# One tile of eight of a weighted scatter-add summed in PSUM instead of sent by indirect DMA, in a four-layer graph network on one Trainium2 core

## The chip, the cores and the metric

The program runs on one core of a Trainium2 chip. The metric is the device time of one execution in microseconds (us). Each kernel is a single launch; the engines are PE (matrix multiplies; PEld is its weight load), DVE (the vector engine), ACT, POOL (which also writes the descriptors of indirect DMAs) and SP (which only issues DMAs and reads registers).

## The reference

A stack of graph layers over 12,500 nodes with 32 channels and 212,500 edges that are sorted by `dst`. Every layer starts with a layer norm `h = norm(x)` and adds its result to `x`. Layer 0 is an edge tensor product summed by `dst`; layer 2 a mean over neighbours; layer 3 three spline convolutions. The layer that the change is about is layer 1:

```python
# layer 1 (cut to what matters)
sums = zeros(12500, 32).at[src].add(edge_weight[:, None] * h[dst])   # weighted scattering
x = x + sums @ L1_weight
```

The edges are sorted by `dst`, so the rows `h[dst]` of neighbouring edges lie close together in memory. The rows `src` to which the products are added are in no order, and an edge tile can name the same row twice.

## The kernel before, in words

**Stages.** `gnn_kernel` runs one stage after the other with a barrier of all engines between them: `stage_windows` (for each 1024 edges, the first node of a window of 128 nodes; also `iota_c` and `ident`), `stage_tiles` (edge lists turned so that an edge tile of 128 lies down the partitions), `stage_basis`, `stage_load`, a layer norm, `stage_tensor_product`, `stage_add_product`, a layer norm, `stage_scatter`, `stage_scattered_product`, and then layers 2 and 3.

**The scatter stage.** The 212,992 padded edges are 208 groups of J = 8 tiles of P = 128 edges. `stage_scatter` works a group at a time, unrolled four times (U = 4). All order between engines is written out by hand with semaphores. For each group:

- SP loads `ids`, `rel`, `val` (1024 entries each) and the window `win` of 128 table rows (lines 1570 to 1573).
- PE copies each tile's `src` and `rel` column along the free dimension with 16 small matmuls against `ident` (`spread_rows`, line 1707), picks the rows `h[dst]` with 8 matmuls (line 1721), and adds up, inside each tile, the products whose `src` is equal (line 1727, into `totals`).
- DVE compares (`pick`, `same`; lines 1668 and 1670), finds whether an equal `src` stands earlier in the tile (`before` = `same` times a triangle, line 1676; `later`, line 1679), and writes `row` (line 1689): the node for the last of equal edges, a spare row for the others. It then weights the picked rows (`msg`, line 1693).
- ACT copies `totals` to `acc` (line 1640).
- POOL sends the 8 tiles, one indirect DMA with `compute_op=ADD` for each (line 1624), in turn into four tables `sums_d[0..3]` in device memory. A DMA into a table waits until the last one into the same table has landed, so four are under way.

Two semaphores tie the stage to POOL. At `j == 3` of a group, once the DMA four before (the last of the group ahead) has landed, POOL's sequencer raises `flushed` (line 1623); DVE's `row` and ACT's `acc` of the next group wait for it. POOL's group waits for `rows_ready` and `kept`.

Ahead of the loop the four tables are set to zero by DMA from `zero` (line 1566), and POOL's first scatter waits for that. `stage_scattered_product` then loads the four tables, adds them up and multiplies by `L1_weight`.

Of the kernel before, what the change touches and what calls it, by code (L numbers as in the profile page):

```python
# [6 lines left out]
I32 = mybir.dt.int32  # L7
F16 = mybir.dt.float16
BF16 = mybir.dt.bfloat16
ALU = mybir.AluOpType  # L10
# [4 lines left out]
P = 128  # L15
J = 8
# [81 lines left out]
def stage_windows(nc, ctx, dst, dstrel_d, base_d, passes_d, iota_c, ident):  # L98


    m = Maker(nc, ctx)
    H = NG // 2
    dsti = m.sb("dsti", [H, 2 * GROUP], I32)
    dstf = m.sb("dstf", [H, 2 * GROUP])
    low = m.sb("low", [H, 2])
    high = m.sb("high", [H, 2])
    lowi = m.sb("lowi", [H, 2], I32)
    spani = m.sb("spani", [H, 2], I32)
    row = m.sb("row", [1, NG], I32)
    rowmax = m.sb("rowmax", [1, 1], I32)  # L110
    span_d = nc.dram_tensor("span_d", (NG,), I32).ap()
    loaded, made, stored, spanned, zeroed, kept = (m.sem(n) for n in (
        "win_loaded", "win_made", "win_stored", "win_spanned", "win_zeroed", "win_kept"))
    ready = m.sem("win_ready")
    with nc.Block() as block:
        @block.gpsimd
        def _(pool):
            pool.iota(iota_c[:, :], [[1, W]], base=0, channel_multiplier=0,
                      allow_small_or_imprecise_dtypes=True)
            pool.memset(ident[:, :], 0.0).then_inc(zeroed, 1)  # L120
            pool.wait_ge(zeroed, 1)
            pool.affine_select(out=ident[:, :], in_=ident[:, :], compare_op=ALU.not_equal, fill=1.0, base=0,
                               pattern=[[-1, P]], channel_multiplier=1)

        @block.sync
        def _(sp):
            sp.dma_start(dsti[:, :], dst.rearrange("(s e) -> s e", s=H)).then_inc(loaded, 16)
            sp.wait_ge(ready, 1)
            sp.dma_start(dstrel_d.rearrange("(s e) -> s e", s=H), dstf[:, :]).then_inc(stored, 16)
            sp.dma_start(base_d.rearrange("(s e) -> s e", s=H), lowi[:, :]).then_inc(stored, 16)  # L130
            sp.dma_start(span_d.rearrange("(s e) -> s e", s=H), spani[:, :]).then_inc(spanned, 16)
            sp.wait_ge(spanned, 16)
            sp.dma_start(row[:, :], span_d.rearrange("(a s) -> a s", a=1)).then_inc(spanned, 16)
            sp.wait_ge(ready, 2)
            sp.dma_start(passes_d.rearrange("(a s) -> a s", a=1), rowmax[:, :]).then_inc(kept, 16)
            sp.wait_ge(kept, 16)
            sp.wait_ge(stored, 32)

        @block.vector
        def _(dve):  # L140
            chain = Chain(dve, made)
            rel = dstf[:, :].rearrange("s (g e) -> s g e", g=2)
            dve.wait_ge(loaded, 16)
            chain.do(dve.tensor_copy(dstf[:, :], dsti[:, :]))
            dve.tensor_reduce(low[:, :], rel, AX_X, ALU.min).then_inc(made, 1)
            dve.tensor_reduce(high[:, :], rel, AX_X, ALU.max).then_inc(made, 1)
            chain.n += 2
            dve.wait_ge(made, chain.n)
            chain.do(dve.tensor_tensor(rel, rel, bc(low[:, :], [H, 2, GROUP], 2), ALU.subtract))
            chain.do(dve.tensor_copy(lowi[:, :], low[:, :]))  # L150
            chain.do(dve.tensor_tensor(spani[:, :], high[:, :], low[:, :], ALU.subtract))

            dve.tensor_scalar(spani[:, :], spani[:, :], W.bit_length() - 1, None,
# [2017 lines left out]
```

## Time and profile before

| what | value |
|---|---|
| median of 3 runs | 14101.92 us (14096.99 to 14105.12) |
| the profiled execution's own time | 14103.39 us |
| its span (first to last instruction) | 14101.6 us |
| mean granted clock of PE | 0.868 of full speed |
| PE busy | 10471.2 us, 74% of the span |
| POOL busy | 10091.6 us, 72% |
| ACT busy | 8119.4 us, 58% |
| DVE busy | 6938.9 us, 49% |

Busy shares are averages over stages that have different limits, so they do not say what a change of one stage is worth. Rows of a timeline give the start and the duration of an instruction in us; `[x <-y]` is the time that the engine stood idle before it, and what released it.

### The profile page before, as it was taken

To read this page: it belongs to the slowest core of one execution; us is meant where nothing else is said; L and a number is where in the kernel's file an instruction comes from. 1 tells how busy PE (TensorE), PEld (TensorE's weight loads), DVE (VectorE), ACT (ScalarE), POOL (GpSimd) and SP (SyncE) were. 2 spreads that over 40 slices of the span, in tenths; PEclk is the share of its full clock that TensorE was granted. 3 is DMA by queue.
4 is the path that set the end of the run, shared out by engine and by line. 5 is a ranking of instruction groups with operands and counts; after the bars stand their busy time and mean duration, and the time that the engine had idled before them with its cause. 6 is when DMAs were issued, how large, how long until landed. Compare 5 with 4: busy or idle time off the path is not lost. (4 is left out here: it accounts for less than half of the span.)

```text
span 14101.6 us, 308796 instructions
## 1 busy us (share of the span) xinstructions
PE 10471.2 (74%) x84193; PEld 7207.9 (51%) x84193; DVE 6938.9 (49%) x21031; ACT 8119.4 (58%) x30514; POOL 10091.6 (72%) x9413
## 2 busy tenths in 40 slices
PE   1888888777778777689996666666666666666666
PEld 0444444477777777678884333333333333333333
DVE  4888888743343433355553333334333334333333
ACT  3444444300000000077776888886888886988887
POOL 1666666488888888677774777775777775777775
PEclk6999999866666667689998999998999998999998
DMA  3333333222222222200001111111111111111111
GB/s 92 69 69 69 69 70 69 66 11 11 11 11 11 11 11 11 27 16 12 12 12 20 21 21 21 21 21 21 21 21 21 21 21 21 21 21 21 21 21 21
DMA packets 1053795, 400.66 MB, mean 28 GB/s; under 512 B 784264, under 2 KB 1021010, under 8 KB 1051216
## 3 DMA queue, kind: packets, MB, share of 16 engines
q0 software_dynamic: 486272, 154.13, 11.8%
q1 hardware_dynamic: 508798, 122.34, 4.4%
q10 hardware_dynamic: 58656, 123.36, 3.3%
q8 instruction: 32, 0.52, 0.0%
q14 instruction: 37, 0.30, 0.0%
HBM read 320.58 MB, written 78.54 MB: 28 GB/s over the span
## 5 line engine op out<-in xcount | busy, mean ns | idle before, releaser
L785 POOL DMA_INDIRECT got_s<-table,idx_s x4992 | 4777.2, 957 | 1604.6 <-issue 1476.2
L829 ACT ACTIVATE xk_s<-got_s,bas_s 128x32 f32<-128x32 f32 x19968 | 4421.1, 309 | 374.0 <-DMA got_s<-table,idx_s 360.4
L941 PE MATMUL cross_s<-spot_s,xk_s 128*128 128x256 f32 x9984 | 3452.4, 438 | 1541.4 <-ACT xk_s L829 1291.9
L941 PEld LDWEIGHTS cross_s<-spot_s,xk_s 128*128 128x128 f32 x9984 | 1627.9, 201 | 3287.2 <-issue 1724.7
L1624 POOL DMA_INDIRECT sums_d<-sc_acc,sc_row x1664 | 2626.9, 1579 | 543.0 <-issue 542.4
L844 DVE TENSOR_TENSOR agg<-agg,out_s 128x16 f32 x5040 | 820.4, 163 | 3779.3 <-PE out_s L899 3773.2
L1087 POOL DMA_INDIRECT p_got<-table,p_idx x1672 | 1610.6, 963 | 776.4 <-issue 475.7
L878 DVE TENSOR_TENSOR spot_s<-bas_s,place_s 128x256 f32<-128x256 f32 x4992 | 2079.9, 417 | 8.3 <-issue 0.4
L1640 ACT ACTIVATE sc_acc<-sc_totals 128x256 f32<-128x256 f32 x208 | 79.9, 384 | 3078.4 <-PE sc_totals L1727 3078.4
L797 ACT ACTIVATE kept_s<-cross_s 128x512 f32<-128x512 f32 x2496 | 1456.1, 583 | 276.3 <-PE cross_s L941 275.4
L1223 DVE TENSOR_TENSOR p_prod<-p_ys,p_hid 128x1024 f32<-128x1024 f32 x1248 | 1469.4, 1219 | 56.3 <-PE p_ys L1381 6.5
L526 POOL DMA_INDIRECT n_got<-table,n_idx x1040 | 1059.3, 1019 | 322.2 <-issue 314.4
L899 PE MATMUL out_s<-kept_s,wt_s 128*32 128x128 f32 x20160 | 807.2, 309 | 498.0 <-ACT kept_s L797 494.3
L555 ACT ACTIVATE n_kept<-n_crossing 125x400 bf16<-125x400 f32 x2496 | 1038.3, 563 | 56.5 <-PE n_crossing L690 23.7
L1727 PE MATMUL sc_totals<-sc_msg,sc_same 128*128 128x32 f32 x3328 | 587.5, 342 | 612.2 <-DVE sc_msg L1693 612.2
L899 PEld LDWEIGHTS out_s<-kept_s,wt_s 128*32 128x32 f32 x20160 | 605.4, 122 | 768.7 <-issue 763.0
L690 PE MATMUL n_crossing<-n_hot,n_owner 128*128 128x400 f16 x2496 | 900.4, 361 | 54.9 <-DVE n_hot L635 54.2
L1689 DVE TENSOR_TENSOR sc_row<-sc_move,sc_srcf 128x8 int32<-128x8 f32 x208 | 34.8, 167 | 1835.6 <-POOLq L1623 1835.6
L664 PE MATMUL n_out<-n_kept,n_terms 125*96 125x96 bf16 x10500 | 937.0, 217 | 0.0
L664 PEld LDWEIGHTS n_out<-n_kept,n_terms 125*96 125x96 bf16 x10500 | 860.4, 134 | 146.6
L1381 PE MATMUL p_ys<-p_stk,p_wy 32*128 32x256 f32 x9984 | 716.8, 401 | 262.2 <-DVE p_prod L1223 218.1
L1727 PEld LDWEIGHTS sc_totals<-sc_msg,sc_same 128*128 128x128 f32 x3328 | 560.8, 263 | 651.5 <-DVE sc_msg L1693 651.5
(288 smaller groups left out, 13661.4 us busy)
## 6 DMA issues: line engine op xcount, KB each, us to landing
p_hid<-hid_d ACTq DMA_DIRECT2D x209, 512.0 KB
got_s<-table,idx_s POOLq DMA_INDIRECT x4992
bas_s<-basis_d SPq DMA_DIRECT2D x624, 80.0 KB
p_win<-table SPq DMA_DIRECT2D x1680, 2.0 KB
p_got<-table,p_idx POOLq DMA_INDIRECT x1672
sums_d<-sc_acc,sc_row POOLq DMA_INDIRECT x1664
basis_d<-ba_basis SPq DMA_DIRECT2D x13, 1280.0 KB
n_got<-table,n_idx POOLq DMA_INDIRECT x1040
```

Of the source, the lines that this page charges most:

```text
L526: pool.indirect_dma_start(out=got[b][:, j, 0:C], out_offset=None, in_=table[:, :], in_offset=bass.IndirectOffsetOnAxis(ap=idx[b][:, j:j + ...
L664: ins = pe.matmul(out[b][0:TERMS, 0:SLOTS * WT], terms[:, a, :], kept[b][:, a, :], start=(a == 0), stop=(a == NB - 1))
L785: pool.indirect_dma_start(out=got[b][:, j, :], out_offset=None, in_=table[:, :], in_offset=bass.IndirectOffsetOnAxis(ap=idx[b][:, j:j + 1] ...
L797: act.activation(kept[s][:, :, 2 * r * WT:2 * (r + 1) * WT], cross[r][:, :, :, :].rearrange("p k t n -> p k (t n)"), ACT.Copy).then_inc(mo ...
L829: ins = act.activation(xk[s][:, j, k, :], got[b][:, j, :], ACT.Copy, scale=bas[b][:, j, k:k + 1])
L878: dve.tensor_tensor(spot[s][:, j, :, :], bc(bas[b][:, j, 4:20], [P, K12, WT], 2), bc(place[s][:, j, :], [P, K12, WT], 1), ALU.mult).then_i ...
L899: ins = pe.matmul(out[s][C * q:C * q + C, 0:J * WT], wt[:, 4 * i + q, :], kept[s][:, 4 * i + q, :], start=(i == 0), stop=(i == K12 // 4 - 1))
L941: ins = pe.matmul(cross[j // 2][:, :, j % 2, :], xk[s][:, j, :, :].rearrange("p k c -> p (k c)"), spot[s][:, j, :, :].rearrange("p k n -> ...
L1087: pool.indirect_dma_start(out=got[b][:, j, 0, :], out_offset=None, in_=table[:, :], in_offset=bass.IndirectOffsetOnAxis(ap=idx[b][:, j:j + ...
L1223: dve.tensor_tensor(prod[(b + r) % 2][:, 2 * k:2 * k + 2, :].rearrange("p q (s n) -> p q s n", s=2), ys[:, 2 * k:2 * k + 2, :].rearrange(" ...
L1624: pool.indirect_dma_start(out=sums_d[k][:, :], out_offset=bass.IndirectOffsetOnAxis(ap=row[b % 2][:, j:j + 1], axis=0), in_=acc[b % 2][:, ...
L1727: ins = pe.matmul(totals[b % 2][:, C * j:C * j + C], same[b % 2][:, j, :], msg[b % 2][:, j, :], start=True, stop=True)
```

## The change

`stage_windows` is gone; `iota_c` and `ident` are made in `stage_tiles`, which also stores the `src` values and the places in the window (`srcf_d`, `rel_d`) in device memory. The zeros of the four tables are written from the start of `stage_tensor_product`, from ACT's queue. The factor TANH_GAIN moves from `nrm_all` to `stage_add_product`, so that `nrm_all` (the edge weights) can serve the scatter stage too.

In `stage_scatter` the eighth tile of each group (BANKED = 1) is no longer sent. Its sums are kept for all 12,500 nodes in seven PSUM banks (125 partitions by 100 nodes by 32 channels): DVE makes `owner` (which partition a `src` belongs to), `hot` (which of 100 nodes in it) and `wide` = `hot` times the message, 128 by 3200 elements; PE adds `owner`ᵀ `wide` into the banks with seven matmuls in each group. The other seven tiles go by indirect DMA as before. The copies that PE made along the free dimension come by DMA now (`line`, 128 by 896 in each group; `rel`). Rows are picked by one matmul of 128 by 256 from eight windows of 16 rows. At the end the banks are copied to `h`, and `stage_scattered_product` adds the four tables to it.

```diff
@@ stage_scatter, SP @@
-                for buf, view in zip((ids[b], rel[b], val[b]), views):
-                    sp.dma_start(buf[:, :], view[g].rearrange("a p j -> (a p) j")).then_inc(loaded[b], 16)
-                sp.dma_start(win[b][:, :], table[bass.ds(start, W), :]).then_inc(loaded[b], 16)
+            def load_line(group, slot):
+                sp.dma_start(line[slot][:, :, :].rearrange("p t e -> p (t e)"),
+                             line_v[group, 0:SENT * P].broadcast_to([P, SENT * P])).then_inc(line_loaded[slot], 16)
...
+                        sp.wait_ge(drawn, m)
+                        for t in range(J):
+                            sp.dma_start(win[b][WT * t:WT * t + WT, t, :], table[bass.ds(starts[t], WT), :])\
+                              .then_inc(win_loaded[b], 16)
+                        sp.wait_ge(compared, m + 1)
+                        load_line(bass.ds(group + 1, 1), (b + 1) % U)
@@ stage_scatter, POOL @@
-                        for j in range(J):
-                            k = j % TABLES
+                        for j in range(SENT):
+                            turn, k = divmod(b * SENT + j, TABLES)
@@ stage_scatter, DVE @@
+                        dve.wait_ge(summed, m)
+                        dve.wait_ge(widened, m)
+                        for i in range(BANKED):
+                            dve.tensor_scalar(owner[s][i][:, :], iota_c[:, 0:P], part[:, tile, i], None, ALU.is_equal)\
+                               .then_inc(picked, 1)
+                            dve.tensor_scalar(hot[s][i][:, :], iota_c[:, 0:NB], key[:, tile, i], None, ALU.is_equal)\
+                               .then_inc(picked, 1)
+                        compare(group + 1, (b + 1) % U, uses(trip, b, 1), s, dve.snap(m + 1))
+                        dve.wait_ge(drawn, m + U)
+                        dve.tensor_tensor(msg[s][:, :, :], drawn_ps.rearrange("p (j c) -> p j c", c=C),
+                                          bc(nrm_all[:, bass.ds(group * J, J)], [P, J, C], 2), ALU.mult).then_inc(weighed, 1)
+                        dve.wait_ge(weighed, m)
+                        dve.wait_ge(picked, (m + 1) * (2 * BANKED))
+                        dve.tensor_tensor(wide[s][0][:, :, :], bc(hot[s][0][:, :], [P, NB, C], 2),
+                                          bc(msg[s][:, SENT, :], [P, NB, C], 1), ALU.mult).then_inc(widened, 1)
@@ compare(), in place of the same steps on 8 tiles @@
+                dve.tensor_tensor(same[s][:, :, :], line[slot][:, :, :], bc(srcf[s][:, :], [P, SENT, P], 2), ALU.is_equal)\
+                   .then_inc(compared, 1)
+                dve.tensor_scalar(move[:, :], srcf[s][:, :], -1.0, spare[:, 0:1], ALU.mult, ALU.add).then_inc(steps, 1)
+                dve.wait_ge(compared, n + U)
+                dve.tensor_tensor(before[:, :, :], same[s][:, :, :], bc(lower[:, :], [P, SENT, P], 1), ALU.mult)\
+                   .then_inc(steps, 1)
+                dve.wait_ge(steps, step + STEPS + 2)
+                dve.tensor_reduce(later[:, :], before[:, :, :], AX_X, ALU.max).then_inc(steps, 1)
...
+                if not first:
+                    dve.wait_ge(flushed, n - 1)
+                dve.tensor_tensor(row[slot][:, :], move[:, :], srcf[s][:, :], ALU.add).then_inc(rows_ready, 1)
@@ stage_scatter, PE @@
+                        pe.matmul(drawn_ps, placeT[s][:, :], win[b][:, :, :].rearrange("p t c -> p (t c)"),
+                                  start=True, stop=True).then_inc(drawn, 1)
...
+                        banked((b + 1) % 2)
+                        pe.wait_ge(compared, m + U)
+                        pe.wait_ge(weighed, m)
+                        for j in range(SENT):
+                            ins = pe.matmul(totals[:, C * j:C * j + C], same[(b + 1) % 2][:, j, :],
+                                            msg[s][:, j, :], start=True, stop=True)
@@ stage_tensor_product, ACT @@
+            for k in range(TABLES):
+                rows = sums_d[k][0:full * P, :].rearrange("(p b) c -> p (b c)", p=P)
+                for first in range(0, full * C, 784):
+                    act.dma_start(rows[:, first:first + 784], zero[:, 0:784]).then_inc(sums_cleared, 16)
@@ gnn_kernel @@
-        stage(stage_windows, dst, dstrel_d, base_d, passes_d, iota_c, ident)
```

`line`, `row`, `acc` have four buffers each now, and `flushed` starts one higher, so POOL may lag DVE and ACT by one group more than before. The next two pieces are DVE's instructions of one group; first those of the kernel before, from the release by POOL (`sc_row`) on, where `ISA` and `REGISTER_ALU` are waits and address arithmetic.

```order
L1689 TENSOR_TENSOR sc_row<-sc_move,sc_srcf 128x8
L1693 TENSOR_TENSOR sc_msg<-sc_picked,sc_val 128x256
L1648 CAST sc_srcf<-sc_ids 128x8
...
L1668 TENSOR_SCALAR sc_pick<-sc_rels,sc_node 128x512
L1670 TENSOR_TENSOR sc_same<-sc_srcs,sc_srcf 128x512
...
L1676 TENSOR_TENSOR sc_before<-sc_same,sc_lower 128x1024
```

And the same place of the changed kernel:

```order
L1644 TENSOR_TENSOR sc_row<-sc_move,sc_srcf 128x7
L1690 REGISTER_ALU
L1690 TENSOR_TENSOR sc_msg<-sc_shared,nrm_all 128x256
L1693 REGISTER_ALU
L1694 TENSOR_TENSOR sc_wide_0<-sc_hot_0,sc_msg 128x3200
L1680 TENSOR_SCALAR sc_placeT<-sc_rel,sc_node 128x128
...
L1684 TENSOR_SCALAR sc_owner_0<-iota_c,sc_part 128x128
...
L1686 TENSOR_SCALAR sc_hot_0<-iota_c,sc_key 128x100
...
L1626 COPY sc_srcf<-idx_all 128x7
L1631 TENSOR_TENSOR sc_same<-sc_line,sc_srcf 128x896
L1633 TENSOR_SCALAR sc_move<-sc_srcf,sc_spare 128x7
L1635 TENSOR_TENSOR sc_before<-sc_same,sc_lower 128x896
```

The 3200-wide `sc_wide` comes right behind `sc_msg`, both of its inputs lie in SBUF, and `sc_same`, which read `sc_srcs` in PSUM, reads `sc_line` in SBUF. On PE one group was this before:

```order
L1727 MATMUL sc_totals<-sc_msg,sc_same 128x32 x8
...
L1721 MATMUL sc_picked<-sc_win,sc_pick 128x32 x8
...
L1707 MATMUL sc_srcs<-ident,sc_srcf 128x128 x4
L1707 MATMUL sc_rels<-ident,sc_rel 128x128 x4
L1707 MATMUL sc_srcs<-ident,sc_srcf 128x128 x4
L1707 MATMUL sc_rels<-ident,sc_rel 128x128 x4
```

and is this now:

```order
L1734 MATMUL sc_shared<-sc_win,sc_placeT 128x256
L1736 REGISTER_ALU
L1712 MATMUL sc_bank<-sc_wide_0,sc_owner_0 128x512 x6
L1712 MATMUL sc_bank<-sc_wide_0,sc_owner_0 128x128
L1744 MATMUL sc_shared<-sc_msg,sc_same 128x32 x7
```

PE's 32 small matmuls of a group have become 15, of which seven are wide (3200 columns together).

## Rows read from the trace of the kernel before

**Rows 1.** Busy time of each engine by stage, the scatter loop in the row from 2790

```profile
core 0: us, PE busy (x) PEld busy (x) DVE busy (x) ACT busy (x) POOL busy (x), PEclk, DMA share, GB/s
...
2747.00:2790.00 43.00, 18.68 (x111) 18.50 (x111) 13.62 (x21) 0.38 (x1) 2.84 (x8) 0.59 0.41 154
2790.00:5923.50 3133.50, 2447.96 (x13235) 2397.07 (x13234) 1234.94 (x2273) 79.50 (x207) 2626.91 (x1664) 0.68 0.28 11
5923.50:5960.00 36.50, 0.39 (x2) 0.39 (x3) 10.17 (x6) 0.00 (x0) 0.20 (x1) 0.50 0.70 176
```

**Rows 2.** The line of the scatters: duration in ns, minimum/median/maximum

```profile
L1624 POOL DMA_INDIRECT sums_d<-sc_acc,sc_row x1664: 1543/1552/2313, 2790.0 to 5921.9; - x185
```

**Rows 3.** Groups of DVE and PE in the scatter loop: busy, mean ns | idle before

```profile
L1624 POOL DMA_INDIRECT sums_d<-sc_acc,sc_row x1664 | 2626.9, 1579 | 543.0 <-issue 542.4 <-DMA sums_d<-sc_acc,sc_row 0.6
L1727 PE MATMUL sc_totals<-sc_msg,sc_same 128*128 128x32 f32 x3312 | 585.6, 342 | 612.2 <-DVE sc_msg L1693 612.2
L1679 DVE TENSOR_REDUCE sc_later<-sc_before 128x8 f32<-128x1024 f32 x207 | 252.5, 1220 | 7.1
L1689 DVE TENSOR_TENSOR sc_row<-sc_move,sc_srcf 128x8 int32<-128x8 f32 x207 | 34.7, 167 | 1835.6 <-POOLq L1623 1835.6
```

**Rows 4.** Timeline of POOL, from the last scatter of one group on

```profile
4988.09 1.55 POOL L1624 DMA_INDIRECT sums_d<-sc_acc,sc_row  x1 [0.30 <-issue]
4989.94 1.55 POOL L1624 DMA_INDIRECT sums_d<-sc_acc,sc_row  x1 [0.30 <-issue]
...
4993.66 1.55 POOL L1624 DMA_INDIRECT sums_d<-sc_acc,sc_row  x1 [0.31 <-issue]
4995.52 1.98 POOL L1624 DMA_INDIRECT sums_d<-sc_acc,sc_row  x1 [0.30 <-issue]
```

**Rows 5.** Timeline of DVE over the same stretch

```profile
4991.27 0.17 DVE L1689 TENSOR_TENSOR sc_row<-sc_move,sc_srcf 128x8 int32<-128x8 f32 x1 [8.89 <-POOLq L1623]
4991.48 0.42 DVE L1693 TENSOR_TENSOR sc_msg<-sc_picked,sc_val 128x256 f32<-128x256 f32 x1
...
4994.84 1.23 DVE L1676 TENSOR_TENSOR sc_before<-sc_same,sc_lower 128x1024 f32<-128x1024 f32 x1
4996.10 1.22 DVE L1679 TENSOR_REDUCE sc_later<-sc_before 128x8 f32<-128x1024 f32 x1
```

**Rows 6.** A group later, both engines: the scatter that overlaps L1676

```profile
5009.82 1.23 DVE L1676 TENSOR_TENSOR sc_before<-sc_same,sc_lower 128x1024 f32<-128x1024 f32 x1
...
5010.79 1.68 POOL L1624 DMA_INDIRECT sums_d<-sc_acc,sc_row  x1 [0.30 <-issue]
```

**Rows 7.** DVE instructions of other stages, nearest in shape to the new ones

```profile
L593 DVE TENSOR_TENSOR agg<-h,n_terms x1: 3491/3491/3491, 6010.6 to 6010.6; 125x3200 f32<-125x3200 f32 x1
L365 DVE TENSOR_SCALAR ba_clip<-ba_raw x13: 348/349/352, 69.4 to 226.2; 128x384 f32<-128x384 f32 x13
L404 DVE TENSOR_SCALAR ln_var<-ln_var x8: 188/190/191, 263.3 to 7490.2; 125x50 f32<-125x50 f32 x8
```

**Rows 8.** PE's wide matmuls in other stages: records, min/median/max ns

```profile
L1391 PE MATMUL p_sums<-p_prod,p_adder x5008: 592/617/1062, 307.4 to 2690.5; 128*32 128x512 f32 x193
L941 PE MATMUL cross_s<-spot_s,xk_s x9984: 379/454/797, 7551.6 to 14038.9; 128*128 128x256 f32 x200
```

**Rows 9.** Timeline at the edges: first loads, tensor product, first zeros, first scatter

```profile
0.80 0.44 SPq L127 DMA_DIRECT2D dsti<-in_dst_dram  x1
29.83 0.42 SPq L183 DMA_DIRECT2D ti_dsti<-in_dst_dram  x1
...
280.88 0.31 ACT L1163 ACTIVATE p_wsc<-p_w2s 16x128 f32<-16x128 f32 x1 [7.80 <-DMA p_w2s<-in_L_gnn_W_dram]
...
286.73 0.94 SPq L1032 DMA_DIRECT2D w_scaled_d<-p_wsc  x1
...
325.12 0.62 ACTq L1121 DMA_DIRECT2D p_hid<-hid_d  x1
...
2790.01 1.68 POOL L1624 DMA_INDIRECT sums_d<-sc_acc,sc_row  x1 [36.45 <-issue]
```

More of the change, by code:

```diff
@@ L95, in bc @@
     return ap.unsqueeze(axis).broadcast_to(shape)
[L98 to L153, printed above, removed]
-                              ALU.logical_shift_right).then_inc(ready, 1)
-            dve.wait_ge(spanned, 32)
-            dve.tensor_reduce(rowmax[:, :], row[:, :], AX_X, ALU.max).then_inc(ready, 1)
@@ L1550, in stage_scatter @@
[L1550 to L1558 removed]
+    zero = m_.sb("sc_zero", [P, C])
+    full = (NODES + SPARE) // P
+    node = m_.sb("sc_node", [P, 1])
+    sixteen = m_.sb("sc_sixteen", [P, 1])
+    base_sb = m_.sb("sc_base_sb", [1, T], I32)
+    bank = [m_.ps(f"sc_bank{i}", [P, 512]) for i in range(BANKS)]
@@ new lines, in _ @@
+            chain.do(dve.tensor_copy(base_sb[:, :], base_all[:, :]))
+            dve.sem_inc(moved, 2)
+            for b in range(2):
+                for i in range(BANKED):
+                    chain.do(dve.memset(wide[b][i][:, :, :], 0.0))
+                    chain.do(dve.memset(owner[b][i][:, :], 0.0))
+            dve.sem_inc(based, 1)
+            dve.sem_inc(widened, 1)
+            dve.sem_inc(steps, STEPS)
+            dve.sem_inc(rows_ready, 1)
+            dve.sem_inc(picked, 2 * BANKED)
@@ L1657, in _ @@
+            chain.do(dve.tensor_scalar(part[:, :, :], key[:, :, :], 1.0 / NB, -0.495, ALU.mult, ALU.add))
+            whole(part[:, :, :])
+            chain.do(dve.scalar_tensor_tensor(out=key[:, :, :], in0=part[:, :, :], scalar=-float(NB), in1=key[:, :, :],
+                                              op0=ALU.mult, op1=ALU.add))
+            compare(0, 0, 1, 1, 1, True)
+            passes = passes_of(dve)
+            with dve.Fori(0, passes) as p:
                 with dve.Fori(0, TRIPS) as it:
@@ L1712, in _, with banked @@
-            with pe.Fori(0, number_of_passes(pe, passes_sb, base_loaded)) as p:
-                spread_rows(0, 0, p * TURNS_P + 1)
+            def banked(s, start=False, stop=False):
+                for i in range(BANKED):
+                    for n in range(BANKS):
+                        width = min(512, ALL - 512 * n)
+                        ins = pe.matmul(bank[n][:, 0:width], owner[s][i][:, :],
+                                        wide[s][i][:, :, :].rearrange("p b c -> p (b c)")[:, 512 * n:512 * n + width],
+                                        start=start, stop=stop and i == BANKED - 1)
+                    if start:
+                        break
+                ins.then_inc(summed, 1)
@@ L1723, in _ @@
[L1723 to L1728 removed]
+                        trip = pe.snap(p * TRIPS + it)
+                        m = pe.snap(trip * U + b + 1)
```

365 lines of the change are left out of this document (192 added, 173 removed).

## The prediction, made before the changed kernel was run

> **What bounds the kernel now.** I first read the busy time by stage [rows 1]. The change rewrites one stage, the scatter loop, which lasts 3133.5 us of the 14101.6; the stages before and after it lose or gain only at their edges. In the loop POOL is busy 2626.9 us of 3133.5, PE 2448 at a granted clock of 0.68, DVE only 1235, ACT 80, and the DMA engines 28%. Then I read the line of the scatters and what stood idle before them [rows 2, 3]: 1664 scatters, median 1552 ns, with 543.0 us of "issue" between them (0.33 us each) and nothing else. So POOL never waits for another engine: it writes descriptors back to back, and every other engine waits for it. DVE's `row` stood idle 1835.6 us for POOL's sequencer [rows 3]. A scatter with the gap in front of it takes 1.55 + 0.30 = 1.86 us (in the timeline 4988.09, 4989.94 [rows 4]); eight make 14.86 us, and a group takes 3133.5 / 208 = 15.06 us. The 0.20 us that are left over are the key to this change.
>
> **Where the 0.20 us come from.** In the timeline one scatter in each group is longer. The one that starts at 4995.52 takes 1.98 us [rows 4]; DVE's L1676, a tensor_tensor with both inputs in SBUF, runs from 4994.84 to 4996.07 [rows 5]. The scatter ends at 4997.50, 1.43 us after L1676 ended. A group later L1676 runs from 5009.82 to 5011.05 and the scatter from 5010.79 takes 1.68 us, to 5012.47: 1.42 us after the end again [rows 6]. An undisturbed scatter takes 1.55. So 0.13 us after its start a scatter needs something that such a DVE instruction holds; if the instruction runs at that moment, the scatter stands still until it ends, and then needs another 1.42 us. Outside that moment nothing is lost: L1676 also overlaps the last 0.37 us of the scatter from 4993.66, which keeps its 1.55 [rows 4, 5]. L1679, with one SBUF input, follows at once and lengthens nothing.
>
> The Trainium skill has this in "SBUF — State Buffer", section "Who interferes with whom": an instruction of VectorE with two SBUF inputs contends with a GpSimd instruction that reads SBUF, and the holder keeps the port for its whole instruction. The same section also says that a tensor_tensor did not stall descriptor writing in a probe, since it takes only the read side. The rows above show a stall of a scatter, so I go by the first statement; the second is the first rival below.
>
> **The change in the loop.** *Removed:* one scatter of eight: 1.86 us a group, 386 us in all. This is the whole gain, since POOL alone is the bound. Seven take 13.0 us.
>
> *Added on DVE:* `wide`, 3200 elements with two SBUF inputs. The nearest row is L593, also 3200 wide: 3.49 us [rows 7]. From L1676, 1024 in 1.23 us, it would be 3.8. I take 3.5. This is longer than the 1.86 us between two scatters, so it can't miss: from whatever moment it starts, it covers the reading moment of at least one scatter. The stall is 3.5 us less the time from its start to the next reading moment, so between 3.5 - 1.86 = 1.65 and 3.5 us.
>
> *Where it starts.* Let E be the end of a group's last scatter. `row` starts 1.63 us after E (4988.09 + 1.55 = 4989.64, and 4991.27 [rows 4, 5]): that is the landing of this scatter, and the changed kernel waits for the same one. `msg` starts 0.21 us behind `row` and takes 0.42, and a dependent instruction follows 0.03 to 0.04 behind [rows 5]. So `wide` starts at E + 2.29, if the two pieces of address arithmetic in between cost nothing. The reading moments are at E + 0.30 + 0.13 = 0.43, then 2.29, 4.15 and 6.0. It is a toss-up whether the one at 2.29 is caught; the arithmetic makes `wide` a little late, so I take it as mostly not caught. Then `wide` holds until E + 5.8 and the scatter that should read at 4.15 stands still for 1.65 to 1.8 us: I take 1.7. If it is caught, the stall is 3.5.
>
> *What follows `wide`:* `placeT`, `owner`, `hot` and a copy of 7 columns, nearest rows 0.19 us for 50 and 0.35 for 384 columns [rows 7]; about 0.65 to 0.9 us together. Then `same`, 896 wide, now with both inputs in SBUF: 1.23 x 896/1024 = 1.1 us. Then `move`, and `before`, again 1.1 us. The scatter that stood still reads as `wide` ends; the next one reads 1.86 us later. `same` ends at 0.65 + 1.1 = 1.75 after `wide`, `before` runs from about 1.8 to 2.9. So the next scatter meets either the tail of `same` (0 to 0.2 us), the gap, or the head of `before` (1.0). By the row durations it is the head of `before`: 1.0 us. Bounds: 0 and 1.1.
>
> A group is then 13.0 + 1.7 + 1.0 = 15.7 us, against 15.06: 208 x 0.64 = +133 us. Bounds: 13.0 + 1.65 = 14.65 (-85 us) and 13.0 + 3.5 + 1.1 = 17.6 (+530 us).
>
> *Cover for the rest.* DVE: about 0.17 + 0.42 + 3.5 + 0.8 + three instructions of 1.1 + 0.4 = 8.6 us a group, under 15. PE: 3200 columns are 25 times 128; the 128x512 records of L1391 take 617 ns, the 256-wide ones of L941 454 [rows 8], and an f32 matmul shows as two records, so 14 records are at most 8.6 us at those rows' near-full clock, with 14 records of `totals` at 0.18 (585.6/3312 [rows 3]) and the draw some 12 us. That fits under 15.7 while the clock is granted. The DMA engines lose one scatter in eight and gain a copy of 128 by 896; they were at 28%. `line` is asked for groups ahead. POOL may lag by two groups, so none of these sets the end.
>
> **The edges.** *`stage_windows` gone:* the loads of `stage_tiles` start at 0.80 instead of 29.83 [rows 9]: -29 us; its new stores end long before its DVE chain does. *The zeros:* the first scatter came 2790.01 - 2747 = 43 us into the stage, behind the tables' zeros [rows 1, 9]. Now it comes behind two 3200-wide fills (3.5 each by L593), `compare` twice (4 us each), two rounds of the seven wide matmuls (6 to 9 us each, more at a low clock) and `totals`: 25 to 40 us, I take 33: -10. *In the tensor product* ACT issues 16 DMAs first, 0.62 us each by its own DMA row [rows 9]: 10 us ahead of the work at 280.88, on which the store at 286.73 waits; some 4 us late from that, and the zeros (6.3 MB; the loop's start moved 154 GB/s [rows 1], so about 40 us) run beside the weights' small transfers. Bounds 0 and 25; I take +10. *`stage_scattered_product`:* 36.5 us at 176 GB/s, DMA-bound [rows 1], same bytes: -1. Sum of the edges: -30.
>
> **Sum.** The profiled execution took 14103.4 us; 14103.4 + 133 - 30 = 14206. It lies 1.5 us above the median of the runs, so I predict 14205.
>
> **Rivals.**
> 1. *The port is not what stalls the scatter (or `wide` leaves it free).* For it: most scatters run at 1552 ns beside other DVE work [rows 2]. Against: the two ends at exactly 1.42 us after L1676. A group takes 13.0 to 13.3 us: 208 x -1.9 - 30 = -425, 13680. Chance 0.05.
> 2. *`wide` just misses, and so do `same` and `before`* (the other side). Place: the two gaps above. Price: 1.7 + 0 to 0.2. A group is 14.7 to 14.9: -75 to -33 - 30, about 14020. It decides if DVE's small instructions take over 0.1 us more than I took, so that `before` starts after the reading moment. Chance 0.21.
> 3. *`wide` mostly catches the earlier scatter.* Place: E + 2.29; decided by less than 0.05 us, while L1676, which hangs on the same release, lay 0.3 us apart against the scatters in the two groups shown (1.98 and 1.68 us [rows 4, 6]), so a mix of both is possible. Group 16.6 without `before`, 17.5 with it; a half-and-half mix 16.3: +230 to +475, so 14330 to 14580. Chance 0.31.
> 4. *PE becomes the bound.* The loop now runs at a mean clock of 0.68 [rows 1], so in part at the lower level. L1391's longest record is 1062 ns [rows 8]; 14 of those are 14.9 us, and with `totals` and the draw a group is about 19: +820 - 30, 14890. Against it: in this loop PE is full of small matmuls with waits between them, and over the whole execution, most of it wide matmuls, the granted clock is 0.868. Chance 0.05.
>
> **How the numbers follow.** My forecast has 0.38, its own range 14130 to 14290. The range reaches from the middle of rival 2 to the upper end of rival 3, 14010 to 14580, and leaves out rivals 1 and 4 and some tails. Within 0.2% (28 us, about what a measurement of this kernel can tell from no change) means a group of 15.07 to 15.34, the seam between rival 2 and the forecast: 0.09. Faster: rival 1 and most of rival 2, 0.24. Slower: 0.67.
>
> **What would show it.** One scatter in each group of seven lasts 3.2 to 3.4 us (or 5.0, rival 3), with DVE's `wide` ending 1.42 us before its end; the next one 2.5 us (or 1.55 to 1.8, rival 2); the other five 1.55. Idle time before the scatters stays "issue" of 0.30. DVE's `row` still waits for POOL, now about 6 us a group. The prediction is wrong if all scatters stay at 1.55 (rival 1), or if POOL shows waits for ACT's `acc` (rival 4).

## The result, and the profile after

| | before | after |
|---|---|---|
| median of 10 runs each, us | 14103.67 (14096.99 to 14105.81) | 14061.28 (14056.03 to 14063.3) |
| span of the profiled execution, us | 14101.6 | 14061.3 |
| one group of the scatter loop, us | 15.06 | 15.03 |

The ratio is 0.997, with a 95% interval of 0.9961 to 0.998: faster by 0.3%. The forecast was 14205, slower by 0.7%. The time lies inside the range of 14010 to 14580, but on the other side of no change, and outside the forecast's own 14130 to 14290. The busy time by stage after, with the scatter loop in the second row (columns as in [rows 1]):

```profile
core 0: us, PE busy (x) PEld busy (x) DVE busy (x) ACT busy (x) POOL busy (x), PEclk, DMA share, GB/s
2736.50:2763.00 26.50, 14.85 (x44) 7.73 (x44) 21.68 (x36) 0.36 (x1) 4.57 (x13) 0.77 0.21 63
2763.00:5888.70 3125.70, 2275.94 (x6224) 1352.58 (x6224) 1754.38 (x2489) 75.61 (x210) 2682.50 (x1456) 0.73 0.34 43
5888.70:5924.00 35.30, 0.21 (x1) 0.21 (x2) 13.70 (x8) 0.00 (x0) 0.20 (x1) 0.50 0.76 182
```

The loop lasts 3125.7 us, 7.8 less than before [rows 1]. There are 208 scatters fewer and yet POOL is busy longer, 2682.5 us in place of 2626.9. The rest of the 40.3 us lies at the edges. The line of the scatters, what POOL waited for, and DVE's wait for POOL:

```profile
L1580 POOL DMA_INDIRECT sums_d<-sc_acc,sc_row x1456: 1543/1551/4488, 2763.1 to 5887.1; - x182
  issue: 462.3, 1448
```

```profile
DVE sc_row L1644 <- POOLq L1579: 1268.9, 204, 7.9
```

The median scatter is 1551 ns as before [rows 2]. POOL still waits for nothing but its own issue, and `row` still waits 6.2 us a group for POOL. One group, DVE and POOL:

```profile
5009.30 0.17 DVE L1644 TENSOR_TENSOR sc_row<-sc_move,sc_srcf 128x7 int32<-128x7 f32 x1 [6.22 <-POOLq L1579]
5009.81 1.55 POOL L1580 DMA_INDIRECT sums_d<-sc_acc,sc_row  x1 [0.30 <-issue]
5009.98 3.49 DVE L1694 TENSOR_TENSOR sc_wide<-sc_hot,sc_msg 128x3200 f32<-128x3200 f32 x1
5011.67 3.23 POOL L1580 DMA_INDIRECT sums_d<-sc_acc,sc_row  x1 [0.30 <-issue]
5013.39 0.28 DVE L1680 TENSOR_SCALAR sc_placeT<-sc_rel,sc_node 128x128 f32<-128x128 f32 x1
5013.71 0.29 DVE L1684 TENSOR_SCALAR sc_owner<-iota_c,sc_part 128x128 f32<-128x128 f32 x1
5013.91 0.51 DVE L1686 TENSOR_SCALAR sc_hot<-iota_c,sc_key 128x100 f32<-128x100 f32 x1
5014.16 0.27 DVE L1626 CAST sc_srcf<-idx_all 128x7 f32 x1
5014.54 1.09 DVE L1631 TENSOR_TENSOR sc_same<-sc_line,sc_srcf 128x896 f32<-128x896 f32 x1
5015.20 1.85 POOL L1580 DMA_INDIRECT sums_d<-sc_acc,sc_row  x1 [0.30 <-issue]
5015.68 1.08 DVE L1635 TENSOR_TENSOR sc_before<-sc_same,sc_lower 128x896 f32<-128x896 f32 x1
```

`wide` ends at 5009.98 + 3.49 = 5013.47. The third scatter of the group, which started at 5011.67, ends 1.43 us later, at 5014.90. The fourth starts at 5015.20 and reads 0.13 us later, at 5015.33, while `same` runs until 5015.63. It ends 1.42 us after that, and so takes 1.85. `before` starts at 5015.68, too late to be met. `msg`, between `row` and `wide`, and a few of DVE's short instructions are left out of these rows. Over all 208 groups the third scatter takes 3.26 us on the mean, the fourth 1.86, and the other five 1.55 to 1.57. With the gaps that is 13.0 + 1.71 + 0.30 = 15.0 us. Before, the eight took 14.86 and the stall in the fourth of them 0.21 on the mean (1.76 in place of 1.55 us; [rows 4, 6] show two of them).

### The profile page after: what moved, and what is told of

Read it like the earlier page. It is cut to its first block and busy times, and to the rows that moved or that the text cites. A ratio compares the mean times of both kernels' runs of the same rounds, so it can differ in the third digit from the quotient of the medians.

```text
span 14061.3 us, 300000 instructions
## 1 busy us (share of the span) xinstructions
PE 10310.1 (73%) x77117; PEld 6168.4 (44%) x77117; DVE 7459.3 (53%) x21255; ACT 8115.5 (58%) x30517; POOL 10130.1 (72%) x9210
## 5 line engine op out<-in xcount | busy, mean ns | idle before, releaser
L1580 POOL DMA_INDIRECT sums_d<-sc_acc,sc_row x1456 | 2682.5, 1842 | 464.7 <-issue 462.3
L1599 ACT ACTIVATE sc_acc<-sc_shared 128x224 f32<-128x224 f32 x208 | 74.4, 358 | 3047.8 <-PE sc_shared L1744 3047.8
L1712 PE MATMUL sc_bank<-sc_wide,sc_owner 128*128 128x512 f32 (+1 forms) x2940 | 1529.2, 683 | 35.6 <-DVEq L1652 34.2
L1712 PEld LDWEIGHTS sc_bank<-sc_wide,sc_owner 128*128 128x128 f32 x2940 | 723.7, 246 | 906.7 <-issue 868.2
L1744 PE MATMUL sc_shared<-sc_msg,sc_same 128*128 128x32 f32 x2912 | 554.6, 357 | 588.2 <-DVE sc_msg L1690 588.2
```

The source lines that it names most:

```text
L1580: pool.indirect_dma_start(out=sums_d[k][:, :], out_offset=bass.IndirectOffsetOnAxis(ap=row[b][:, j:j + 1], axis=0), in_=acc[b][:, j, :], i ...
L1712: ins = pe.matmul(bank[n][:, 0:width], owner[s][i][:, :], wide[s][i][:, :, :].rearrange("p b c -> p (b c)")[:, 512 * n:512 * n + width], s ...
```

## The experiments

All are edits of the changed kernel, timed in three rounds against the kernel before on the same chip, so the ratios are to that kernel. It took 14084 to 14098 us on these chips and 14104 in the runs of the result, so some 20 us between two times tell nothing by themselves; the length of a group is read from each run's trace. "Position" is a scatter's place among the seven of its group. E is the end of the seventh.

**Does the length of `wide` or its second SBUF input stall the scatter?** In `wide_psum2` the last tile's message goes to free columns of a PSUM bank. TensorE's totals, which write into the same bank, then also wait for `wide`:

```diff
-                        dve.tensor_tensor(wide[s][0][:, :, :], bc(hot[s][0][:, :], [P, NB, C], 2),
-                                          bc(msg[s][:, SENT, :], [P, NB, C], 1), ALU.mult).then_inc(widened, 1)
+                        dve.tensor_tensor(last_ps.unsqueeze(1), drawn_v[:, SENT:J, :], ..., ALU.mult).then_inc(lasted, 1)
...
+                        dve.tensor_tensor(wide[s][0][:, :, :], bc(hot[s][0][:, :], [P, NB, C], 2),
+                                          bc(last_ps, [P, NB, C], 1), ALU.mult).then_inc(widened, 1)
```

> The weighted last tile (32 columns) is written into unused columns of the PSUM bank of drawn_ps, so that the multiply that makes wide reads one input from SBUF (hot) and one from PSUM; nothing that is computed changes. It also costs one small DVE instruction more in a group, and TensorE's totals now start behind wide. Theory 1 (a scatter cannot take its rows while a DVE instruction with two SBUF inputs runs, and that alone makes the third scatter of a group 3.26 us instead of 1.55): the third scatter goes back to about 1.56 us, wide still takes about 3.5 us, one scatter of the group still meets the end of same or of before (0.3 to 1.0 us), group 15.03 - 1.71 = 13.3 us, up to 14.0 where before is met in place of same; time 14061 - 208 x 1.7 = about 13700 us (13650 to 13850). Theory 2 (it is any long DVE instruction, or the length of the multiply, whatever its inputs): third scatter stays 3.2 us, group 15.0, 14060 us. Theory 3 (TensorE becomes the bound, as its totals stand behind wide): scatters 1.55 us but the first of a group is late, with gaps ahead of it, group over 13.6 us, above 13770 us.

13755.86 us, ratio 0.9758 (0.9742 to 0.9774). A piece of the timeline of this run:

```profile
4999.57 3.49 DVE L1700 TENSOR_TENSOR sc_wide<-sc_hot,sc_shared 128x3200 f32<-128x3200 f32 x1 [0.20 <-DVE sc_msg L1695]
5001.05 1.55 POOL L1582 DMA_INDIRECT sums_d<-sc_acc,sc_row  x1 [0.30 <-issue]
...
5006.16 1.09 DVE L1633 TENSOR_TENSOR sc_same<-sc_line,sc_srcf 128x896 f32<-128x896 f32 x1 [2.18 <-PE sc_shared L1751]
5006.62 2.06 POOL L1582 DMA_INDIRECT sums_d<-sc_acc,sc_row  x1 [0.30 <-issue]
```

`wide` takes its 3.49 us as before, and the scatter inside it keeps its 1.55; so do all 376 scatters of this run that had `wide` running 0.13 us after their start. So it is the second SBUF input and not the length. `same` now waits for TensorE's totals and drifts against the scatters. Positions six and seven lose 0.40 and 0.11 us to it on the mean, and a group is 13.52 us. Theory 1 holds, inside its range.

**Another engine.** In `wide_act` ScalarE makes `wide`:

```diff
+                        for c in range(C):
+                            ins = act.activation(wide[b % 2][0][:, :, c], hot[b % 2][0][:, :], ACT.Copy,
+                                                 scale=msg[b % 2][:, SENT, c:c + 1])
+                        ins.then_inc(widened, 1)
```

> wide is made on ScalarE, by 32 activations of 128x100 (hot times one column of the weighted last tile) instead of one DVE multiply of 128x3200; nothing that is computed changes. Theory 1 (only the two SBUF inputs of the DVE multiply stall the scatter): third scatter 1.56 us, ScalarE takes 8 to 11 us of a group in its own time, one scatter still meets same or before (0.3 to 1.0 us), group 13.3 to 14.0 us, time 13650 to 13850 us. Theory 2 (what stalls the scatter is the traffic of wide to SBUF, 1.6 MB written, whoever writes it): the stall of 1.7 us stays or spreads over several scatters, group 15.0 us, 14060 us. If ScalarE takes over 13 us for the 32, it is the bound: group by its busy time.

14833.79 us, ratio 1.0521 (1.0503 to 1.0538): slower by 5%.

```profile
5003.84 7.58 PE L1708 MATMUL sc_bank<-sc_wide,sc_owner 128*128 128x512 f32 x14 [7.97 <-ACT sc_wide L1604]
...
5013.02 0.36 ACT L1599 ACTIVATE sc_acc<-sc_shared 128x224 f32<-128x224 f32 x1 [9.23 <-PE sc_shared L1740]
5013.28 7.97 ACT L1604 ACTIVATE sc_wide<-sc_hot,sc_msg 128x100 f32<-128x100 f32 x29
5014.34 2.35 POOL L1580 DMA_INDIRECT sums_d<-sc_acc,sc_row  x1 [5.67 <-ACT sc_acc L1599]
```

(The row of the activations ends with its view, at 29 of 32.) The stall under `wide` is gone: position three takes 1552 ns on the mean. The time came out wrong for a cause that none of the theories had. ACT's queue holds the copy to `acc`, which waits for the totals, ahead of the next `wide`. The totals stand behind the matmuls that read the last `wide`. So ACT and PE take turns, 8.8 us of activations, then some 9 of matmuls, and POOL waits 5.9 us for `acc` in each group of 18.74.

**Is the failed step the time between `wide` and `same`?** `choose_late` moves `owner` and `hot` to just ahead of the wait for the last move:

```diff
-                        for i in range(BANKED):
-                            dve.tensor_scalar(owner[s][i][:, :], ...); dve.tensor_scalar(hot[s][i][:, :], ...)
-                        compare(group + 1, (b + 1) % U, uses(trip, b, 1), s, dve.snap(m + 1))
+                        compare(group + 1, (b + 1) % U, uses(trip, b, 1), s, dve.snap(m + 1), choose=choose)
```

> The two compares that make owner and hot (0.29 and 0.52 us after wide) are moved from between wide and same to just ahead of the wait for the last move, so that same and before start some 0.55 to 0.8 us earlier after wide; nothing else is changed. Theory 1 (the forecast's step after wide failed only because the small instructions between wide and same take 1.07 us and not 0.65 to 0.9; at 1.07 the next scatter reads beside the last 0.3 us of same): now same ends before the fourth scatter reads and before's start is at its reading moment or just ahead, the fourth scatter takes 2.4 to 2.6 us instead of 1.86, group 15.55 to 15.7 us, time 14061 + 208 x 0.55 to 0.65 = 14170 to 14200 us. Theory 2 (the 0.30 us are a fixed tail of the stall of wide, whatever comes after it): fourth scatter stays 1.85, group 15.03, 14061 us. Theory 3 (the fourth now slips past both): fourth 1.55, group 14.73, 14000 us.

14044.23 us, ratio 0.9962 (0.9948 to 0.9976). The number missed, since the edit did not do what it was for:

```profile
5014.20 0.28 DVE L1682 TENSOR_SCALAR sc_placeT<-sc_rel,sc_node 128x128 f32<-128x128 f32 x1
5014.70 0.49 DVE L1626 CAST sc_srcf<-idx_all 128x7 f32 x1 [0.22 <-issue]
5015.28 1.09 DVE L1631 TENSOR_TENSOR sc_same<-sc_line,sc_srcf 128x896 f32<-128x896 f32 x1
5016.01 1.78 POOL L1580 DMA_INDIRECT sums_d<-sc_acc,sc_row  x1 [0.30 <-issue]
```

`wide` ended at 5014.28 and `same` starts 1.00 us later, against 1.07 with both compares there. The copy of seven columns now shows 0.49 us with 0.22 of issue ahead of it. In the changed kernel these lay beside `owner` and `hot`. The fourth scatter meets 0.25 us of `same` in place of 0.30, and takes 1.78. So `copy_early` moves the copy as well, out of the head of the comparison:

```diff
+                dve.tensor_copy(srcf[1 - s][:, :], idx_all[:, bass.ds((group + 1) * J, SENT)]).then_inc(floated, 1)
+                if choose is not None:
+                    choose()
                 dve.wait_ge(steps, step + STEPS + 4)
```

> Like the kernel with owner and hot made just ahead of the wait for the last move, and the copy into srcf for the next comparison moved there too. Only placeT (0.28 us) then stands between wide and same. In the changed kernel same starts 1.06 us after wide's end and the fourth scatter meets its last 0.30 us; with owner and hot alone moved it started 1.00 us after and the fourth met 0.25 us of it, since the copy's own latency had taken their place. Theory 1 (the fourth scatter reads 1.86 us after wide's end, and whatever two-SBUF-input DVE instruction runs then is what it waits for; the forecast had before there): same now starts 0.45 to 0.65 us after wide's end and ends ahead of the fourth's reading moment, before starts at or ahead of it, the fourth scatter takes 2.4 to 2.6 us in place of 1.86, group 15.5 to 15.8, time 14160 to 14220 us, the forecast's own state. Theory 2 (the queue's own instructions, registers and waits, hold same back whatever stands there): same still 0.9 to 1.06 after wide, group 14.9 to 15.03, 14040 to 14060 us.

14169.97 us, ratio 1.0055 (1.0038 to 1.0072), group 15.57:

```profile
5011.27 3.49 DVE L1699 TENSOR_TENSOR sc_wide<-sc_hot,sc_msg 128x3200 f32<-128x3200 f32 x1
...
5015.23 1.09 DVE L1632 TENSOR_TENSOR sc_same<-sc_line,sc_srcf 128x896 f32<-128x896 f32 x1 [0.27 <-issue]
...
5016.37 1.08 DVE L1636 TENSOR_TENSOR sc_before<-sc_same,sc_lower 128x896 f32<-128x896 f32 x1
5016.49 2.39 POOL L1580 DMA_INDIRECT sums_d<-sc_acc,sc_row  x1 [0.30 <-issue]
```

`same` starts 0.47 us after `wide`'s end. The fourth scatter reads at 5016.62, when `before` has run for 0.25 us, and ends 1.43 us after it. Work taken off the road between `wide` and `same` made the kernel slower, a group by 0.54 us, 113 us in the loop, because it let the next instruction slide under a scatter. This is the state that the forecast had described.

**Does the stall follow the moment at which `wide` starts?** `idle1` and `idle2` put one and two instructions of 1.09 us ahead of `wide`:

```diff
+                        dve.tensor_reduce(idle[:, :], before[:, :, :], AX_X, ALU.max).then_inc(idled, 1)
```

> One more DVE instruction of 1.09 us (a maximum over before again, one SBUF input, result not used) stands between msg and wide, so that wide starts 1.09 us later against the scatters; nothing that is computed changes. Theory 1 (the group is 13.0 us of seven scatters plus the stall, which ends 1.43 us after wide does, so a later wide makes a longer stall until it slips behind the next scatter's reading moment): wide starts 3.46 us after the group's end instead of 2.37, the third scatter... is read at 2.29 + 1.55 = 3.8 if the second is not stalled: since wide still starts ahead of the third's reading moment (about 3.8 us) or just beside it, the stall grows to about 2.8 us or stays with the next one, group 15.9 to 16.2 us, time about 14061 + 208 x 1.09 = 14290 us. Theory 2 (DVE's work is not on the path, only wide's own length counts): group 15.03, 14061 us. Theory 3 (POOL waits for DVE at the group's start): the gap ahead of the first scatter grows by 1.09, the third scatter stays at 3.26; same time as theory 1, but in another place.

> Two more DVE instructions of 1.09 us (one SBUF input each, results not used) stand between msg and wide of the changed kernel; nothing that is computed changes. With one of them the row of moves came 2.56 us after the group's end in place of 1.67, wide 4.36 us after it, just behind the third scatter's reading moment (4.14), and the fourth took 3.35 us: group 15.17. Rule under test: a scatter that starts at S ends 1.43 us after the end of the two-SBUF-input instruction that runs at S + 0.13. Theory 1 (the rule): with the row at 2.56 again wide starts at 5.45, between the fourth's reading moment... that is 5.99, and so ahead of it, and ends at 8.95; the fourth scatter (start 5.87) takes 4.5 us, the fifth 1.85, group 13.0 + 2.95 + 0.3 = 16.25, 14060 + 208 x 1.2 = 14310 us; should the row come so late that wide passes 5.99, the fifth takes 3.2 to 3.4 and the group is 15.0 to 15.3, 14060 to 14110 us. Theory 2 (the time follows the work that is put in front of wide): 0.14 us per group for each, 15.3, 14125 us. What tells them apart is which scatter is long, and that its end lies 1.43 us behind wide's.

`idle1`: 14092.82 us, ratio 1.002 (1.0 to 1.0041), where 14290 was expected. `idle2`: 14296.07 us, ratio 1.0149 (1.0132 to 1.0166), where about 14310 was expected. The ten runs of `idle1` do not agree: six took 14086 to 14095 us, one 14157 and three 14179 to 14183. The trace is of one of the six, so what follows explains these alone, and what the other four did is not shown. One group of each, first `idle1`, then `idle2`:

```profile
5012.29 3.49 DVE L1698 TENSOR_TENSOR sc_wide<-sc_hot,sc_msg 128x3200 f32<-128x3200 f32 x1
5013.82 3.38 POOL L1582 DMA_INDIRECT sums_d<-sc_acc,sc_row  x1 [0.30 <-issue]
```

```profile
5009.17 3.49 DVE L1700 TENSOR_TENSOR sc_wide<-sc_hot,sc_msg 128x3200 f32<-128x3200 f32 x1
5009.51 4.57 POOL L1582 DMA_INDIRECT sums_d<-sc_acc,sc_row  x1 [0.30 <-issue]
```

Both scatters end 1.42 us after `wide`. In `idle1` `row` came 0.9 us later after E than I had taken. `wide` then started at E + 4.36, just behind the third reading moment (4.14), and the fourth scatter was caught late, for 1.8 us as before. In `idle2` `wide` starts at E + 5.42, 0.6 us ahead of the fourth reading moment, and that scatter takes 4.40 us on the mean: group 16.20. By the traces' groups (15.03, 15.17, 16.20) the first 1.09 us of idle work cost some 30 us, the second some 210. The long scatter ends by the rule in both; the first number failed on the time of `row` (last section).

**How long is the port held?** `wide_split4` issues `wide` in four pieces:

```diff
+                        for q in range(4):
+                            ins = dve.tensor_tensor(wide[s][0][:, Q4 * q:Q4 * q + Q4, :],
+                                                    bc(hot[s][0][:, Q4 * q:Q4 * q + Q4], [P, Q4, C], 2),
+                                                    bc(msg[s][:, SENT, :], [P, Q4, C], 1), ALU.mult)
```

> The multiply that makes wide is issued as four of 128x800 elements, one behind the other, in place of one of 128x3200; nothing that is computed changes. Theory 1 (a waiting scatter gets the port when the DVE instruction that holds it ends, and takes what it needs before the next one's first read): the third scatter waits for the end of one quarter (0.9 us at most, 0.45 on the mean) in place of 1.7 us, group 13.0 + 0.45 + 0.3 = 13.7 to 14.2 us, time 13790 to 13890 us. Theory 2 (DVE's instructions that stand ready one behind the other keep the port between them): the third scatter stays at 3.2 to 3.4 us, group 15.0 to 15.2, 14060 to 14100 us.

13767.96 us, ratio 0.9768 (0.9752 to 0.9785), group 13.66:

```profile
5011.89 3.70 DVE L1696 TENSOR_TENSOR sc_wide<-sc_hot,sc_msg 128x800 f32<-128x800 f32 x4
5012.92 2.28 POOL L1580 DMA_INDIRECT sums_d<-sc_acc,sc_row  x1 [0.30 <-issue]
```

Four pieces in 3.70 us: with 0.985 us each they start 0.905 apart, and the second ends at 5011.89 + 0.905 + 0.985 = 5013.78. The scatter ends at 5015.20, 1.42 us after that, with two pieces still to end. In 165 of the 208 groups a scatter ends so behind the first or the second piece, in three behind the last. No scatter that a piece held took over 2.39 us, so none waited longer than one piece lasts. The waiting scatter gets in between two DVE instructions that stand ready, and DVE loses nothing by it: the next piece ends 0.90 us after the one before, as where no scatter waits. A loop over four slices gives nearly what the PSUM version gives.

**Taking the stall away everywhere, and the zeros.** `all_zeros` is `wide_psum2` with `srcf` and `lower` in PSUM too, and ACT's 16 transfers of zeros behind its two activations in the tensor product; `psum_zeros` has the zeros' move alone on top of `wide_psum2`; `zeros_last` has them at that stage's end.

```diff
-                dve.tensor_tensor(before[:, :, :], same[s][:, :, :], bc(lower[:, :], [P, SENT, P], 1), ALU.mult)\
+                dve.tensor_tensor(before[:, :, :], same[s][:, :, :], bc(lower_ps, [P, SENT, P], 1), ALU.mult)\
```

> As the kernel whose wide reads the weighted last tile from PSUM (13756 us), with two more inputs moved to PSUM: srcf, which same compares with, and lower, which before multiplies with. So no long DVE instruction of the loop reads two inputs from SBUF. Beside that, in the tensor product's start ScalarE issues its 16 transfers of zeros behind its two activations on the second weight in place of ahead of them. Nothing that is computed changes. Theory 1 (two SBUF inputs are the only stall of a scatter): all seven scatters take 1.55 us, group 13.0 us, the loop shorter by 208 x 0.51 = 107 us against 13756; and the tensor product's first message comes up to 12 us earlier: 13640 to 13660 us. Theory 2 (DVE's and TensorE's chain, in which the comparison now stands behind the totals, becomes the bound): scatters of 1.55 us with gaps ahead of the first of a group, group 13.1 to 14, 13660 to 13850 us. If the transfers of zeros were not what delayed the tensor product's start, its first message comes at the same time after the stage's start as before: 42.0 us.

> As the kernel whose wide reads the weighted last tile from PSUM (13756 us), and ScalarE's 16 transfers of zeros at the tensor product's start behind its two activations on the second weight. Nothing that is computed changes. Theory 1 (the 16.7 us that ScalarE spends issuing them stood on the path to the first message): the first message comes 29 to 33 us after the stage's start in place of 42.0, and the time is 9 to 12 us shorter: 13744 to 13747 us. Theory 2 (something else, such as the loads, sets that start): 42 us after the stage's start, 13756 us.

> As the kernel of 13637 us (wide, same and before each with one input in PSUM), with ScalarE's 16 transfers of zeros issued at the end of the tensor product's stage in place of behind its two activations at the start. Nothing that is computed changes. Moving them behind the activations brought the first message only 2.4 us nearer to the stage's start (39.6 us), since the store of the scaled weight then landed behind them. Theory 1 (it is the traffic of the zeros, 6.4 MB, that holds up the small transfers of the weight): the first message comes 29 to 31 us after the stage's start as in the kernel before the change (29.3), 9 to 10 us gained there, and at the stage's end 17 to 24 us of transfers stand in the way of the next stage, so the time is 13640 to 13655 us. Theory 2 (the start has another cause): 39 to 42 us after the stage's start, and 13655 to 13665 us.

`all_zeros`: 13637.38 us, ratio 0.9676 (0.966 to 0.9692). `psum_zeros`: 13752.39, 0.9757 (0.9741 to 0.9773). `zeros_last`: 13635.12, 0.9681 (0.9665 to 0.9698). The scatters of `all_zeros` and their waits, and then DVE's waits:

```profile
L1583 POOL DMA_INDIRECT sums_d<-sc_acc,sc_row x1456: 1543/1551/1676, 2763.8 to 5464.6; - x182
  issue: 442.0, 1370
  DMA sums_d<-sc_acc,sc_row: 18.9, 62
  ACT sc_acc L1602: 7.3, 24
```

```profile
DVE sc_shared L1631 <- PE sc_shared L1744: 706.9, 207, 4.6
DVE sc_row L1649 <- POOLq L1582: 100.8, 120, 1.5
```

No scatter takes over 1676 ns, and a group is 12.99 us: seven times 1.856. POOL is at its own floor. DVE's wait for POOL has shrunk from 1268.9 to 100.8 us, so the other engines' chain is nearly as long; this version ends where another bound begins. It is faster than both kernels by 3%.

The zeros: in `psum_zeros` the first gather came 39.6 us after the stage's start, not 29 to 33. So its time missed too, 13752 in place of 13744 to 13747. ACT's activations no longer waited, but what hangs on the store behind them still came late, beside the zeros' traffic. The start of that stage in the changed kernel, and then in `zeros_last`:

```profile
248.98 0.95 POOL L1019 MEMSET p_zero<- 128x1024 f32 x1 [214.59 <-POOLq L2118]
250.10 16.69 ACTq L1108 DMA_DIRECT2D sums_d<-p_zero  x16
266.83 0.31 ACT L1111 ACTIVATE p_wsc<-p_w2s 16x128 f32<-16x128 f32 x1 [23.27 <-issue]
267.49 0.33 SPq L972 DMA_DIRECT2D w_scaled_d<-p_wsc  x1
290.96 1.10 POOL L1027 DMA_INDIRECT p_got<-table,p_idx  x1 [40.90 <-PEq L1364]
```

```profile
248.79 0.95 POOL L1019 MEMSET p_zero<- 128x1024 f32 x1 [214.41 <-POOLq L2129]
278.26 1.10 POOL L1027 DMA_INDIRECT p_got<-table,p_idx  x1 [28.38 <-PEq L1364]
```

The first gather comes 42.0 us after the start in the one and 29.5 in the other (29.3 before the change). So the 12.6 us lost there are the zeros. Their 16 issues ahead of the activations account for 2.4 (42.0 against 39.6 in `psum_zeros`); the other ten are put down to their traffic, since `all_zeros` (39.5) and `zeros_last` (29.5) differ in nothing but their place. At the stage's end they cost about what they saved: 10 us are gained at the start, and from the stage's last sum to the scatter stage it takes 70.1 us in place of 56.8. 13635 and 13637 are the same time; `zeros_last` was expected at 13640 to 13655.

## Why the prediction was wrong

**Right: POOL is the bound, and what stalls it.** POOL waited for nothing but its issue, before and after. The ends 1.42 to 1.43 us after the DVE instruction with two SBUF inputs came back: 414 of the 415 scatters over 1.6 us in the changed kernel, and long ones in each of the other kernels in which such an instruction overlapped them. "SBUF — State Buffer" of the Trainium skill, section "Who interferes with whom", has the holder keep the shared port for its whole instruction; the trace agrees (third scatter 3.23 us under `wide`), and `wide_split4` shows that it goes over between two instructions. Against the section's remark on a tensor_tensor that did not stall descriptor writing, here one stalls the scatter instruction; which part of that instruction waits is not shown. With that, and with `wide_psum2`, rival 1 is out.

**Half right: the moment.** The ends fit a scatter that needs the port 0.13 us after its start. But whether it is stalled was settled earlier, at about its start. In 20 groups of the changed kernel `wide` started 0.07 to 0.13 us after the second scatter and so ran at that scatter's reading moment, and none of the 20 was stalled:

```profile
3072.04 1.55 POOL L1580 DMA_INDIRECT sums_d<-sc_acc,sc_row  x1 [0.30 <-issue]
3072.11 3.49 DVE L1694 TENSOR_TENSOR sc_wide<-sc_hot,sc_msg 128x3200 f32<-128x3200 f32 x1
3073.89 3.13 POOL L1580 DMA_INDIRECT sums_d<-sc_acc,sc_row  x1 [0.30 <-issue]
```

In `wide_act` `before` started 0.01 to 0.02 us after the first scatter in 151 groups, and these scatters took 1.55 to 1.57 us. Every instruction that stalled a scatter, in all the kernels, had started at least 0.02 us ahead of it. So the moments to compare a start with are E + 0.30, 2.16, 4.02 and 5.87, and `wide` at E + 2.37 stood 0.21 us behind the second of them, where the prediction saw a toss-up over less than 0.05. It bears on `before` too: the fourth scatter starts 1.43 + 0.30 = 1.73 us after `wide`'s end, so a `before` from 1.8 on, as the forecast had it, would have come too late to stall it.

**Right: `wide`.** 3.49 us long (3.5 taken), start at E + 2.37 (2.29 taken), in 204 of the 208 groups behind the start of the second scatter (the others are among the first five). The stall is 1.71 us on the mean (1.7 taken). Rival 3 did not happen.

**The step that failed: "What follows `wide`".** I took 0.65 to 0.9 us for `placeT`, `owner`, `hot` and the copy. They took 1.07. I then worked on with the lower end, 0.65, which put the head of `before` under the fourth scatter for 1.0 us. In fact the tail of `same` lay there, for 0.30 us. That is 0.7 us x 208 = 146 us, and turns +133 us for the loop into about -13; measured -7.8. Only 0.11 us lay between the 1.75 at which `same` was to end and the reading moment at 1.86. A sum over the rows that the prediction names (by its two TENSOR_SCALAR rows, about 0.23, 0.23 and 0.21 us for `placeT`, `owner` and `hot`, and 0.17 for the copy) is an estimate of 0.84, and already puts the tail of `same` there. The sign of the whole forecast hung on it. `copy_early` brought `same` to 0.47 us and with it, `before` from 1.61 us after `wide`'s end, the forecast's state, group 15.57 (15.7 forecast), 14170 us (14205 forecast). The nearest rows gave single durations. In the changed kernel `owner`, `hot`, the copy and `same` started 0.32, 0.20, 0.25 and 0.38 us after the one ahead of each, `hot` showed 0.51 us, and the copy shows 0.27 or 0.49 us according to what stands ahead of it. Why is not shown. I named the price of that in rival 2 ("over 0.1 us more") and gave it 0.21; the outcome is rival 2 with a tail of `same` of 0.30 in place of 0 to 0.2, so a group of 15.03 in place of 14.7 to 14.9.

**The edges, -30 forecast, -32.5 measured, by terms that missed both ways.** That the sums agree is luck. `stage_windows` gone: -30.0 (-29 taken). Tensor product: its first gather 12.6 us late (10 taken), and 6.2 us more up to the scatter stage, which I did not have. First scatter: 26.6 us after the stage's start, -15.8 (-10 taken). The rest of the program: -5.6 (-1 taken). Of the 6.2 us, 5.8 lie between the stage's first gather and its last (2363.6 us against 2357.8). `zeros_last`, with the zeros behind them, still has 4.8 of these, so they are not the zeros. Where they and the 4.6 come from stays open.

**Rival 4** did not happen: the granted clock in the loop rose from 0.68 to 0.73 and PE was busy 2275.9 us of 3125.7.

## What to carry to other kernels

When one engine works back to back and a periodic stall decides, the time hangs on where a few instructions of another engine stand against its reading moments. Half a microsecond there was worth 113 us of the loop, and less work can be slower (`copy_early`). Forecast both phases with their prices, rather than the one that the shortest durations give. Better still, take the coupling away. With one of the two inputs in PSUM, or the instruction cut into pieces, the kernel was 2.3 to 3.2% faster than before the change, where the change by itself gave 0.3%.

## What the runs showed of the hardware that I had not expected

- A ready scatter slips in between two DVE instructions that stand back to back (`wide_split4`: 0.32 us of stall on the mean in place of 1.71).
- A two-input DVE instruction that starts 0.01 to 0.13 us after a scatter does not stall it: 20 of 20 in the changed kernel, 151 of 151 in `wide_act`.
- The landing of the group's last scatter, which releases `row`, went with when SP issues the 448 KB copy of `line`. Issued 3.3 us ahead of E (changed kernel) or more, `row` starts at E + 1.65 to 1.67. Issued 1.5 us ahead (`idle1`, `idle2`), at E + 2.56 and 2.49. In `wide_split4`, where it wanders, `row` comes at E + 2.4 when it is issued 2 to 1 us ahead, at E + 3.2 when 1 to 0, and at E + 1.7 when after E. No run isolates it, so it is a pattern and not a shown cause; that later `row` is what undid the number for `idle1`.
